# Routing order, constant products, one spread tail and a halved final norm in a fused decoder layer

**Trace summary.** One profiled execution on the slowest core, in us unless ns is written; L12 is line 12 of the kernel. 1 busy time (PEld: TensorE's weight loads), 2 busy tenths in 40 slices (PEclk: granted clock), 3 DMA queues, 4 the chain that ended last, 5 costly groups with the idle time before them and its releaser, 6 DMA issues.

```text
span 451.8 us, 9710 instructions
## 1 busy us (share of the span) xinstructions
PE 384.8 (85%) x2933; PEld 217.9 (48%) x2964; DVE 281.4 (62%) x783; ACT 245.3 (54%) x495; POOL 183.1 (41%) x307
## 2 busy tenths in 40 slices
PE   8987999997999999988978978798888999999500
PEld 3533444443445444532434544356457877778400
DVE  5368688888887887772565777766724433344162
ACT  1102568765576576675666767674305655656314
POOL 3613462655553423243020107278602444444443
PEclk9889899999799999996999999998699999999955
DMA  6472026330122212113553113011111222221053
GB/s 204 159 227 67 27 70 209 109 103 33 56 68 80 66 34 99 27 44 103 159 123 107 54 54 89 12 49 39 45 48 49 61 59 64 59 64 38 33 188 91
DMA packets 30735, 36.94 MB, mean 82 GB/s; under 512 B 4685, under 2 KB 24285, under 8 KB 30573
## 3 DMA queue, kind: packets, MB, share of 16 engines
q1 hardware_dynamic: 20840, 24.17, 17.8%
q10 hardware_dynamic: 7589, 7.65, 6.1%
q0 software_dynamic: 2272, 4.69, 3.1%
HBM read 24.55 MB, written 11.77 MB: 80 GB/s over the span
## 4 chain that ended last, share of the span: by engine, by line
PE 60%; DVE 15%; issue 6%; ACT 6%; DMA 5%; POOL 5%; SPq 1%; ACTq 0%; DVEq 0%; POOLq 0%
PE ov L644 8%; PE sc L586 7%; DVE neg_max L1385 6%; PE st L622 6%; PE mT L851 5%; PE sc L836 4%; PE st L836 4%; PE ov L636 3%; ACT probs L959 2%; DMA Q<-q_rows 2%; PE st L617 2%; PE sc L589 2%; PE tb L678 2%; PE sc L580 1%; PE oT L844 1%
## 5 line engine op out<-in xcount | busy, mean ns | idle before, releaser
L1385 DVE TENSOR_REDUCE neg_max<-sc 128x1 f32<-128x384 f32 (+4 forms) x240 | 137.2, 595 | 62.4 <-PE sc L589 33.4
L959 ACT ACTIVATE probs<-st 128x512 f32<-128x512 f32 (+1 forms) x176 | 94.0, 559 | 61.6 <-PE st L622 58.9
L586 PE MATMUL sc<-K,Q 72*128 72x128 bf16 (+3 forms) x256 | 67.4, 314 | 9.7 <-DVE neg_max L1385 6.8
L1622 POOL TENSOR_SCALAR_AFFINE_SELECT probs<-probs 128x512 f32<-128x512 f32 x64 | 41.2, 645 | 80.6 <-ACT probs L959 79.7
L622 PE MATMUL st<-Q,K 75*128 75x512 bf16 (+3 forms) x256 | 65.7, 310 | 4.6 <-ACT probs L959 2.9
L1724 POOL DMA_INDIRECT y_pairs<-probs,t_at x39 | 37.3, 958 | 60.8 <-ACT probs L1120 60.2
L954 ACT ACTIVATE probs<-st 77x512 f32<-77x512 f32 x64 | 37.5, 594 | 24.7 <-PE st L617 24.3
L644 PE MATMUL ov<-probs,v_unit 128*32 128x128 f32 (+3 forms) x512 | 48.0, 467 | 1.0 <-POOL probs L1622 1.0
L586 PEld LDWEIGHTS sc<-K,Q 72*128 72x128 bf16 x256 | 21.1, 99 | 52.9 <-DVE neg_max L1385 41.9
L1494 DVE COPY t_at<-early 128x2 uint32<-128x2 uint32 x39 | 7.0, 179 | 52.7 <-PE tb L828 52.7
L589 PE MATMUL sc<-causal,ident_bf 128*128 128x128 bf16 (+2 forms) x163 | 39.2, 240 | 0.0
(11 more groups left out here) (250 smaller groups left out, 706.0 us busy)
## 6 DMA issues: line engine op xcount, KB each, us to landing
Q<-q_rows SPq DMA_DIRECT2D x32, 288.0 KB
early<-x_sorted SPq DMA_DIRECT2D x39, 65.0 KB, 1.8
probs<-y_pairs SPq DMA_DIRECT2D x8, 256.0 KB, 5.0
q_rows<-xparts SPq DMA_DIRECT2D x12, 128.0 KB, 2.8
early<-in_w_gate ACTq DMA_DIRECT2D x2, 748.0 KB, 5.3
early<-in_w_up ACTq DMA_DIRECT2D x2, 748.0 KB, 5.1
k_rows<-parts SPq DMA_DIRECT2D x3, 384.0 KB, 2.9
K<-k_rows SPq DMA_DIRECT2D x16, 72.0 KB
```

Source lines behind the costliest of these rows:

```text
L586: nc.tensor.matmul(bank[:, n * w:(n + 1) * w], Q[0:ROWS, u.k, g, i * P:(i + 1) * P], K[0:ROWS, u.k, 0:w], start=(n == 0), stop=False, skip ...
L959: nc.scalar.activation(probs[:, u.off % 2, a:a + w], bank[:, 0:w], ACT.Exp, scale=float(HD) ** -0.5).then_inc(p_ready, 1)
L1385: nc.vector.tensor_reduce(to, of, AX_X, ALU.max, negate=True).then_inc(s_used, 1)
L1622: pool.affine_select(out=diag, in_=diag, compare_op=ALU.is_ge, fill=0.0, base=0, pattern=[[0, G], [1, P]], channel_multiplier=-1).then_inc ...
```

**Old kernel.**

- time, median of 3 runs: 452.03 us (449.73 to 452.61)
- the profiled execution: 453.54 us, span 451.8 us
- mean granted TensorE clock: 0.933 of full speed
- TensorE busy: 384.8 us (85%)
- VectorE busy: 281.4 us (62%)
- ScalarE busy: 245.3 us (54%)
- GpSimd busy: 183.1 us (41%)
- a load of one tile of rows, issue to landing, median of 39: 1.8 us
- chain that ended last: TensorE 60%, VectorE 15%, issue 6%, ScalarE 6%, DMA 5%, GpSimd 5%

**Reference program.**

```python
x = _layernorm(x + _L0_attn_ref(x, wq, wk, wv, wo))            # 16 heads of 8, 4 key heads, rotary, causal
x = _layernorm(x + _L0_xattn_ref(x, ctx, ctx, mask, W_out))    # 16 heads of 8, 77 keys
x = _layernorm(x + _L0_ffn_ref(x, gate_w, Wg, Wu, Wd, Sg, Su, Sd))

def _L0_ffn_ref(...):                                          # E = 8 experts, K = 2, I = 352, shared IS = 176
    logits = x @ gate_w
    top_v, top_i = jax.lax.top_k(logits, K)
    top_p = jax.nn.softmax(top_v, axis=-1)
    combine = zeros((T, E)).at[arange(T)[:, None], top_i].add(top_p)
    g = einsum('th,ehi->tei', x, Wg)
    u = einsum('th,ehi->tei', x, Wu)
    d = einsum('tei,eih->teh', silu(g) * u, Wd)
    expert_out = einsum('te,teh->th', combine, d)
    shared = silu(x @ Sg) * (x @ Su) @ Sd
    return expert_out + shared
```

**Change tried.** It does four things. (1) In the routing of the last batch, the names and weights are written ahead of the ranks' use; ScalarE does the exponential of the gap before the second copies of the rows; VectorE takes the shared expert's sums and products between; and TensorE finishes batch 2 of the shared expert, and then batch 3, with the down products of batch 3 no longer behind the wait for the tile table. (2) Constant products: three ahead of the last transpose of x, three ahead of the last logits, and 12 in place of 26 ahead of the first tile. (3) The tail of the last self batch takes the places of a cross tail: its projection, normalization, transpose, splits and stores go to later cross slots. (4) In the final norm the pair sums are all VectorE's (GpSimd had those of batches 1 and 3), the last batch is done as two halves of two tiles with a store each, and ScalarE does all of the tiles (VectorE had the last one).

The diff, with some of the unchanged lines:

```diff
 BODY = KV
-BUSY_TO_ROWS = 26
+BUSY_TO_ROWS = 12
 BUSY_TO_X, BUSY_TO_SCORES = 14, 26
...
         self.batch = self.n - (B + 1) if self.cross else self.n - 1
+        self.spread = isinstance(it, int) and self.n >= B
...
         t_at = sb("t_at", [P, ROW_BUFS, 2], U32)
-        BY_POOL = (1, 3)
+        f_steps = [(b, range(QT)) for b in range(B - 1)] + [(B - 1, range(h * (QT // 2), (h + 1) * (QT // 2))) for h in range(2)]
         f_mean_var, f_var = sb("f_mean_var", [P, B, QT, 2]), sb("f_var", [P, B, QT])
...
             sem(n) for n in ("gu_ready", "silu_s", "h_ready", "h_free", "d_free"))
-        f_two, f_sum, f_mv, f_neg, f_ve, f_rs, f_sh, f_ln, f_ln_tile, stored = (
-            sem(n) for n in ("f_two", "f_sum", "f_mv", "f_neg", "f_ve", "f_rs", "f_sh", "f_ln", "f_ln_tile", "stored"))
+        f_sum, f_st, f_mv, f_neg, f_ve, f_rs, f_sh, f_ln, stored = (
+            sem(n) for n in ("f_sum", "f_st", "f_mv", "f_neg", "f_ve", "f_rs", "f_sh", "f_ln", "stored"))
...
                     last_tail = Tail(it, kind, 1)
-                    if k == 3 and last_tail.exists and not last_tail.cross:
-                        n = last_tail.n
+                    if (k == 3 and last_tail.exists and not last_tail.cross and not last_tail.spread) or (it, k) == (B + 2, 1):
+                        n = B if last_tail.cross else last_tail.n
                         sp.wait_ge(xlo, n)
...
                     sp.dma_start(y_in[:, b, r].rearrange("p i d -> p (i d)"), of[:, r]).then_inc(y_loaded[b][r], 16)
-            for b in range(B):
-                sp.wait_ge(f_ln, b + 1)
-                if b == B - 1:
-                    sp.wait_ge(f_ln_tile, 1)
-                sp.dma_start(out[b].rearrange("(i p) d -> p i d", p=P), y_out[:, b]).then_inc(stored, 16)
-            sp.wait_ge(stored, 16 * B)
+            for n, (b, tiles) in enumerate(f_steps):
+                sp.wait_ge(f_ln, n + 1)
+                sp.dma_start(out[b].rearrange("(i p) d -> p i d", p=P)[:, tiles[0]:tiles[-1] + 1],
+                             y_out[:, b, tiles[0]:tiles[-1] + 1]).then_inc(stored, 16)
+            sp.wait_ge(stored, 16 * len(f_steps))
...
                         rank_pairs(last_tail.n)
-                    if c == (2 if tail.cross else 1) and k == 3 and tail.exists:
+                    if c == (2 if tail.spread else 1) and k == 3 and tail.exists:
                         attn_transpose(tail.n, tail.cross)
...
                         out_transpose(old)
-                    if c == mid + 1 and k == 3 and tail.exists and not tail.cross:
+                    if c == mid + 1 and k == 3 and tail.exists and not tail.spread:
                         project(tail.n, False)
-                    if c == steps - 1 and k == 0 and last_tail.exists and not last_tail.cross:
+                    if c == steps - 1 and k == 0 and last_tail.exists and not last_tail.spread:
                         x_transpose(last_tail.n, False)
-                    if last_tail.exists and last_tail.cross:
+                    if last_tail.exists and last_tail.spread:
                         if (k, c) == (0, 0):
-                            project(last_tail.n, True)
+                            project(last_tail.n, last_tail.cross)
                         if (k, c) == (1, 2):
-                            x_transpose(last_tail.n, True)
+                            x_transpose(last_tail.n, last_tail.cross)
                     if c == 3 and isinstance(it, int) and it == 0 and 1 <= k < B - 1:
...
                 last.then_inc(h_free, 1)
+            def constant_products(n):
+                for _ in range(n):
+                    nc.tensor.matmul(mT[:, :], ident_bf[:, :], causal[:, :, :].rearrange("p g t -> p (g t)"), start=True, stop=True)
...
                 shared_hidden(1, c)
+            constant_products(3)
             x_transpose(2 * B, True)
+            constant_products(3)
             route_logits(2 * B)
...
             rank_pairs(2 * B)
-            for c in range(SHARED_N):
-                shared_hidden(2, c)
-            for c in range(SHARED_N):
-                shared_down(2, c)
-                shared_hidden(3, c)
+            for b in (2, 3):
+                for c in range(SHARED_N):
+                    shared_hidden(b, c)
+                for c in range(SHARED_N):
+                    shared_down(b, c)
...
             e = experts(0)
-            for c in range(SHARED_N):
-                shared_down(B - 1, c)
-            for _ in range(BUSY_TO_ROWS):
-                nc.tensor.matmul(mT[:, :], ident_bf[:, :], causal[:, :, :].rearrange("p g t -> p (g t)"), start=True, stop=True)
+            constant_products(BUSY_TO_ROWS)
             pe.wait_ge(h_ready, B * SHARED_N)
...
                         load_weights(0)
-                    if c == 1 and k == 1 and last_tail.exists and not last_tail.cross:
+                    if (k, c) == ((2, 3) if last_tail.spread else (1, 1)) and last_tail.exists and not last_tail.cross:
                         act.wait_ge(xrest_s, n + 1)
...
                         copy_out(old)
-                    if c == (3 if tail.cross else 2) and k == 3 and tail.exists:
+                    if c == (3 if tail.spread else 2) and k == 3 and tail.exists:
                         copy_attn(tail.n, tb)
-                    if c == steps - 1 and k == 0 and last_tail.exists and not last_tail.cross:
+                    if (k, c) == ((1, 3) if last_tail.spread else (0, steps - 1)) and last_tail.exists and not last_tail.cross:
                         act.wait_ge(xT_ready, n)
...
                         second_rows(n)
-                if k == 0 and last_tail.exists and not last_tail.cross:
+                if k == (1 if last_tail.spread else 0) and last_tail.exists and not last_tail.cross:
                     wait_apart(act, ln_done, n, passed)
...
             high_rows(2 * B)
+            gap_exp(2 * B)
             second_rows(2 * B)
-            gap_exp(2 * B)
+            for c in range(SHARED_N):
+                shared_silu(2, c)
             high_half(2 * B)
             keep_x(2 * B)
-            for b in range(2, B):
-                for c in range(SHARED_N):
-                    shared_silu(b, c)
+            for c in range(SHARED_N):
+                shared_silu(3, c)
...
                 tile_step(Tile(0, t))
-            for b in range(B):
-                act.wait_ge(f_mv, b + 1)
-                nc.scalar.activation(f_neg_mean[:, b, :], f_mean_var[:, b, :, 0], ACT.Identity, scale=-1.0).then_inc(f_neg, 1)
-                act.wait_ge(f_sh, b + 1)
-                for i in range(QT if b < B - 1 else QT - 1):
+            for n, (b, tiles) in enumerate(f_steps):
+                of = slice(tiles[0], tiles[-1] + 1)
+                act.wait_ge(f_mv, n + 1)
+                nc.scalar.activation(f_neg_mean[:, b, of], f_mean_var[:, b, of, 0], ACT.Identity, scale=-1.0).then_inc(f_neg, 1)
+                act.wait_ge(f_sh, n + 1)
+                for i in tiles:
                     last = nc.scalar.activation(model_order(b, i), unit_order(b, i), ACT.Identity,
...
                     if k == 0 and last_tail.exists:
-                        residual(n, batch, c - 1 if last_tail.cross else c)
-                    if k == 1 and c < 2 and last_tail.exists and last_tail.cross:
+                        residual(n, batch, c - 1 if last_tail.spread else c)
+                    if k == 1 and c < 2 and last_tail.exists and last_tail.spread:
                         normalize(n, range(2 * c, 2 * c + 2))
-                    if k == 0 and last_tail.exists and not last_tail.cross:
+                    if k == 0 and last_tail.exists and not last_tail.spread:
                         if n_new == SELF_N and c in (5, 6):
...
                         norm(old)
-                    if c == steps - 1 and k == 0 and last_tail.exists and not last_tail.cross:
+                    if (k, c) == ((2, 1) if last_tail.spread else (0, steps - 1)) and last_tail.exists and not last_tail.cross:
                         dve.wait_ge(xhi, n)
...
                 choose(B, step)
+            weigh(B)
+            name_rows(B, B - 1)
             place(B, B - 1)
-            name_rows(B, B - 1)
-            weigh(B)
+            shared_add(0)
+            shared_hid(2, 0)
+            shared_add(1)
+            shared_hid(2, 1)
             split_x(B)
-            for c in range(SHARED_N):
-                shared_hid(2, c)
-            shared_add(0)
-            shared_add(1)
             tile_table()
...
-            for b in range(B):
-                whole = x_all[:, b, :]
-                if b in BY_POOL:
-                    dve.wait_ge(f_two, BY_POOL.index(b) + 1)
-                    nc.vector.tensor_tensor(whole, y_in[:, b, 0].rearrange("p i d -> p (i d)"), whole, ALU.add).then_inc(f_sum, TOPK)
-                else:
-                    for r in range(TOPK):
-                        dve.wait_ge(y_loaded[b][r], 16)
-                        if r:
```

(56 more changed lines are left out.)

**Outcome.** Change in run time: -0.91%.

The changed kernel takes 447.09 us (median of 19 runs, 442.95 to 451.08), the kernel before 451.88 us in the same comparison (19 runs, 447.23 to 457.87). The ratio is 0.9909, with a 95% interval of 0.9884 to 0.9934: 4.1 us less (3.0 to 5.2), against 7.5 us forecast. The profiled execution took 445.27 us; its span is 443.5 us, 8.3 us shorter than that of before. The two traces thus lie twice as far apart as the kernels do, and the first thing to do is to cut them into stretches. A ratio is taken over the runs within 1.5% of the fastest of their kernel (16 of the 19 of each here), and of two traces of the experiments, those of the unspread tail and of the second run with 12 products in the kernel before, which came from longer runs, only stretches are read.

The account below looks back on a forecast made before the run. From the end of attention to the last tile TensorE was taken as the bound, except that the first expert tile waits for something else. Sum: 452.0 - 4.5 - 1.5 - 1.5 = 444.5 us, range 440.8 to 448.2.

Parts of the forecast that it names:

- the price of the clock: At the first expert tile: the clock may have dropped by then, taking 0.8 us off the 5.3 us gain.
- slower case: First tiles at half speed (plus 4), rows from 335 (minus 2.4), query loads delayed (plus 1): 454.6 us; over 1% slower 0.03.
- First tile: First expert tile's first transpose, at 337.44 us before, should start near 332 once products stop delaying finished rows: minus 5.3 us.
- Spread tail: Self tail, spread like a cross tail: TensorE's 2.1 us wait becomes some 0.7; with its projection wait, minus 1.5 us.
- Final norm: Kernel end: VectorE alone no longer waits for GpSimd, halves shorten the last chain, ScalarE ends near 445.6: minus 1.5 us.
- The routing order: Ahead of the last scatter: with names and weights first, the row numbers decide instead of the weights, 0.7 us earlier.

**Why the prediction came true in direction and range, and where its sum was off.**

The forecast was 444.5 us (440.8 to 448.2); the kernel takes 447.09 us, inside the range, and the gain of 4.1 us is a little over half of the 7.5 us forecast.

**The main cause.** The tiles are reached sooner, and part of that is lost again to a low clock. In the two traces the first transpose of a tile comes 21.6 us behind the last transposes of x instead of 26.7 us, 5.1 us sooner. Two things make this up. The first rows are loaded at 19.59 us instead of 20.71. And TensorE comes to the constant products at 16.12 us instead of 21.27, since its clock stays at 1.00 up to there (0.76 in the mean before) and it stands idle for 2.2 us on the way in place of 3.3. (Of the idle time, the wait of 2.1 us on the shared expert's sum stands in all four traces of the old order and in none of the new one; how much of the 5.15 us is the order's was not tried by itself.) So its products no longer keep finished rows waiting, as the 26 of the kernel before did for 4 us. But 12 products end before the rows are there. TensorE waits 2.68 us, its granted clock falls from 1.00 to 0.50 (of 2.4 GHz, so 1.2 GHz) for some seven microseconds, and the tiles take 91.3 us instead of 88.7: 2.6 us given back. With 24 products in the changed kernel the first transpose comes just as soon (21.48 us), the clock stays at 1.00, the tiles take 88.9 us, and the ratio to before is 0.984 (0.981 to 0.988) instead of 0.991, some 2.9 us more. The cut from 26 to 12 was thus a loss of some 2.5 us: 26 products from 16.12 us would end at 21.7 us (16.12 + 5.56, an estimate), about when the rows land.

**The step that failed: the price of the clock.** The forecast saw the danger and charged 0.8 us for it, and 4 us in its slower case, for 8 us of low clock; it lasted 6.8 us here and cost about 2.5. Eight traces say the same. The three without a wait for the first rows kept the clock (88.7, 88.8, 88.9 us of tiles). The five in which TensorE waited lost it: waits of 1.14, 1.17, 2.68 and 2.71 us cost 2.3 to 2.5 us against the mean of those three (88.8), one of 1.46 us cost 1.3. A wait of 1.1 us costs as much as one of 2.7. The Trainium skill (TensorE: Matmul & The Clock Gate, What's actually happening) has the gate pass either half or all of the pulses, by how busy the engine has lately been; the traces agree, with 0.50 and 1.00.

**First tile, -5.3 us forecast.** It was -5.1 in the two traces, close in size but not by the steps of the forecast. That the rows set the start once the products are out of the way was right, and they came 1.1 us sooner. But the forecast took it that 12 products in place of 26 were enough to get there, and did not work out when the shorter spell ends: from where the kernel before began it, at 21.27 us, it would end at 24.0 us (21.27 + 2.75, an estimate), 2.7 us sooner than before, or 3.8 us if it also began 1.1 us sooner like the rows, and not 5.3. (It also took 337.44 us, the end of the last product, for the first transpose, which started at 337.28.) The rest came from TensorE reaching the products 5.15 us sooner, which the forecast did not have, and here luck helped. The trace of the kernel before was one in which TensorE ran 10.2 of those 21.3 us at the low clock. In two other executions of the same program, which differed only behind that point, it was 3.4 us, and the products began 18.2 us behind the last transposes of x; 26 of them would then end at 23.8 us (18.2 + 5.6, an estimate), and the tiles would start only 2.2 us earlier by the change, less than the clock costs. The changed kernel holds its clock at 1.00 in this part in each of its traces, and took 112.9 us from the last transposes of x to the last scatter of pairs in both executions traced with 12 products (one of them with the unspread tail); before it was 115.4, or by this estimate 112.5. The Trainium skill (TensorE: Matmul & The Clock Gate, What's actually happening) warns that the same kernel meets the slow clock for a different number of matmuls from run to run; these traces agree, with 10.2 us of it in two of them and 3.4 us in two. With the 2.05 us of the tail and 0.4 us at the end this gives a gain between 2.0 and 5.0 us, and 4.1 were measured. How often each case comes was not counted.

**Fewer products alone.** In the kernel before, 12 in place of 26 products gave ratios of 1.0018 and 0.9927 (the latter by three of ten runs), 18 gave 0.9985, none clear of 1. With 12 the clock takes what the sooner start gives. With 18 the clock stayed at 1.00, and what they bring is not shown: the first transpose came at 22.1 us, where 26 products from the same point would have had it at 23.8 (the estimate above).

**Spread tail, -1.5 us forecast.** The mechanism was right and the size small: the wait on the normalized rows fell from 2.1 to 0.7 us as forecast, and the stretch around this tail took 39.57 us spread against 41.63 unspread (means of three and five traces), 2.05 us less. With the tail alone put back it took 42.01 us.

**Final norm, -1.5 us forecast.** Mis-sized. From the last scatter of pairs to the end of the span it took 25.3 us in four traces of the new norm (25.0 to 25.8) and 25.7 in four of the old one (25.5 to 26.1): 0.4 us, and the two groups overlap. Two steps failed. The forecast had ScalarE's last outputs 1.5 us sooner by a shorter last chain; they came 0.8 us sooner in the mean of the four, and the chain from VectorE's last aggregate to the last tile took 3.30 us instead of 3.45, since ScalarE, GpSimd and ScalarE take turns for each half (negated mean, shift, tiles). And the end behind the outputs was silently taken as unchanged. The last store, half as large, landed 1.84 us behind its issue instead of 2.29, so that the last output was in place 1.2 us sooner; but from its landing to the end of the span 3.23 or 3.24 us passed in each of the four new traces and 2.40 or 2.41 in each of the four old ones. These 0.8 us lie between a drain instruction of SyncE, 0.2 us behind the landing, and the next instruction of GpSimd (2.85 us against 2.01 in the two traces). What GpSimd does there no trace shows, and the cause stays open.

**The routing order.** Right in mechanism: the scatter waits for the row numbers instead of the weights, and starts 7.02 us behind the last transposes of x instead of 8.41. Against the two executions of the old order with less low clock, where it started at 7.50 and 7.61 us, the gain is only 0.5 us. With the six products alone left out it was 7.01 us in one trace, in which the clock fell only behind the ranks; there the tiles were reached 0.3 us later but took 1.2 us less, so what the six are worth is not shown.

**What to carry to other kernels.**

A spell of constant products that bridges a wait should end with the data, not before it: too long costs its own excess, too short costs the low clock behind it, here 2.3 us for a gap of 1.1 us. If the same change makes the engine reach the spell sooner, the old length may be right: here the spell began 5.15 us sooner and 24 products fitted where 26 had been too many. Choose the length from where the spell starts and where the data land in several traces, and check both the wait behind it and the granted clock of the next ten microseconds. And cut two traces into stretches before believing their difference: of 8.3 us between these two, 4.3 lay ahead of the change, and the baseline itself ran the stretch that was to be improved in two different ways. Read the end of a kernel past its last output, too: of 1.2 us won there, 0.8 were lost behind the last landing.

**What the runs showed of the hardware.**

- The indirect scatter of 128 rows took 2.3 us from issue to landing in the median in the first trace of the kernel before with 12 products, but the last one there took 4.47 us; the other 63 scatters of the last batch in the eight traces took 2.25 to 3.37 us. The Trainium skill (DMA: Bandwidth & Descriptors, Anatomy of one DMA — SWDGE (gpsimd) path) gives about 2.0 us of fixed cost for a DMA on this path; the median is near it, the late one is twice that.
- The expert's matmul took 0.47 to 0.50 us at the granted clock of 0.50 and 0.31 us at 1.00; a constant product of 512 columns came every 0.23 us at 1.00 (12 in 2.75 us), and a matmul of 512 columns of the shared expert took 0.63 us at 0.50 and 0.38 at 1.00.
- Half the columns are not half the time: a pair sum took 0.66 to 0.69 us for 512 columns and 0.39 to 0.43 for 256. Of the small steps, GpSimd's power took 0.71 to 0.77 us for two tiles and 1.04 to 1.52 for four, but the negated mean and the shift some 0.20 us each for either.
